# Cross-attention with layer norm: the score maximum in two parts, the second O copy on VectorE, statistics and normalisation later

### What is the reference?

```python
qh = (q @ Wq.T).reshape(B, S, H, dh).transpose(0, 2, 1, 3)      # k, v alike, from the context
scores = jnp.einsum('bhqd,bhkd->bhqk', qh, kh) / math.sqrt(dh)
scores = jnp.where(mask_pad == 0, NEG, scores)
scores = jnp.tril(scores)
scores = jnp.where(scores == 0, NEG, scores)
attw = jax.nn.softmax(scores, axis=-1)
out = jnp.einsum('bhqk,bhkd->bhqd', attw, vh)
out = out.transpose(0, 2, 1, 3).reshape(B, S, E)
out = out @ Wo.T + bo
return layer_norm(out + res, gamma, beta)
```

### What does the change do?

The maximum of a step is taken in two instructions: columns 0 to 1023 as soon as the first two strips of scores are there (a semaphore of its own, s_early), columns 1024 to 3071 when all are; a tensor_tensor joins the two, and TensorE waits for this result. The second O copy of a step goes from ScalarE to VectorE, ahead of the bias. Statistics and aggregation of batch b-3 stand together behind the nonzero test of the batch's first step; before, the statistics stood in the second step of the batch before and the aggregation behind the maximum. ScalarE's normalisation goes behind the exponential of the second step. On GpSimd the bias row is added in the second step rather than the first, scale and shift come behind the triangles, and gamma and beta half a batch later; the last steps are arranged to match.

```diff
--- before.py
+++ after.py
@@ -80,7 +80,7 @@
         s_copy = two("s_copy", [P, SW], BF16)
         all_nonzero = sb("all_nonzero", [P, SW], BF16)
         one_col, total, count_copy = sb("one_col", [P, 1], BF16), sb("total", [1, 1]), sb("count_copy", [1, 512])
-        gmax_p, bias = two("gmax_p", [P, 1]), two("bias", [P, 1])
+        gmax_p, gmax, bias = two("gmax_p", [P, 2]), two("gmax", [P, 1]), two("bias", [P, 1])
         upper, warm = sb("upper", [P, P]), sb("warm", [P, P])
         o_sb = two("o_sb", [P, G, S])
         den_c, rden = sb("den_c", [P, T, HEADS]), sb("rden", [P, T, HEADS])
@@ -304,7 +304,7 @@
         s_ones, s_ok, s_okt, s_allok, s_flag = sems("s_ones", "s_ok", "s_okt", "s_allok", "s_flag")
         s_warm, s_odd, s_late, s_act_warm, s_last_o, s_upper, s_tri_dve, s_count, s_total = sems(
             "s_warm", "s_odd", "s_late", "s_act_warm", "s_last_o", "s_upper", "s_tri_dve", "s_count", "s_total")
-        s_gamma6, s_beta6 = sems("s_gamma6", "s_beta6")
+        s_gamma6, s_beta6, s_early, s_gmax = sems("s_gamma6", "s_beta6", "s_early", "s_gmax")
         s_wq1, s_wk1, s_q0, s_k0, s_q0p, s_k0p, s_oa, s_ob = sems("s_wq1", "s_wk1", "s_q0", "s_k0", "s_q0p", "s_k0p", "s_oa", "s_ob")
         act_warm = sb("act_warm", [P, 1])
         s_last_aT, s_last_aTc, s_last_y, s_last_st, s_last_agg, s_last_var, s_last_rstd, s_last_g, s_last_z, s_last_out = sems(
@@ -444,18 +444,19 @@
 
             for m in range(M):
                 b, j = m // 2, m % 2
-                if j == 0 and has(b - 1):
+                if j == 0 and has(b - 4):
+                    times_gamma(b - 4)
+                    plus_beta(b - 4)
+                if j == 1 and has(b - 1):
                     add_bias(b - 1)
-                if m == M - 2:
+                if m == M - 1:
                     add_bias(L)
+                    times_gamma(L - 3)
+                    plus_beta(L - 3)
+                    scale_and_shift(L - 2)
+                triangles(m)
                 if j == 0 and has(b - 3):
                     scale_and_shift(b - 3)
-                if j == 1 and has(b - 3):
-                    times_gamma(b - 3)
-                    plus_beta(b - 3)
-                if m == M - 1:
-                    scale_and_shift(L - 2)
-                triangles(m)
             times_gamma(L - 2)
             plus_beta(L - 2)
             p = (L - 1) % 2
@@ -522,7 +523,7 @@
                 after(pe, s_exp, 2 * m - 1)
                 early_keys(0, slice(0, 2))
                 late_keys(2)
-                early_keys(1, slice(0, 2))
+                early_keys(1, slice(0, 2)).then_inc(s_early, 1)
                 late_keys(3).then_inc(s_late, 1)
                 after(pe, s_exp, 2 * m)
                 early_keys(2, slice(0, 1))
@@ -538,8 +539,8 @@
                     pe.wait_ge(s_const, 1)
                     pe.wait_ge(s_k0, 2)
                 after(pe, s_oa, m)
-                pe.wait_ge(s_max, m + 1)
-                nc.tensor.transpose(max_ps, gmax_p[m % 2][:, 0:1].broadcast_to([P, P]), ident[:, :]).then_inc(s_tr, 1)
+                pe.wait_ge(s_gmax, m + 1)
+                nc.tensor.transpose(max_ps, gmax[m % 2][:, 0:1].broadcast_to([P, P]), ident[:, :]).then_inc(s_tr, 1)
 
             def pv_early(n, o):
                 g, p, m = n % G, n // G % 2, n // 2
@@ -799,9 +800,10 @@
                     else:
                         take_v(b + 1, A)
                 take_o(2 * m - 2, O_ps[0], s_oa)
-                take_o(2 * m - 1, O_ps[1], s_ob)
                 exp(m, 0)
                 exp(m, 1)
+                if j == 1 and m < M - 1 and has(b - 3):
+                    normalise(b - 3)
                 if m == 1:
                     take_v(1, A)
                 if j == 0 and b < L:
@@ -824,12 +826,27 @@
 
         @block.vector
         def _(dve):
-            def score_max(m):
-                dve.wait_ge(s_s, m + 1)
-                after(dve, s_zero, m - 1)
+            def score_max(m, rest):
+                part = slice(1024, SW) if rest else slice(0, 1024)
+                if rest:
+                    dve.wait_ge(s_s, m + 1)
+                else:
+                    dve.wait_ge(s_early, m + 1)
+                    after(dve, s_zero, m - 1)
+                    after(dve, s_gmax, m - 1)
+                nc.vector.tensor_scalar(s_copy[m % 2][:, part], s_ps[:, :, :].rearrange("p a n -> p (a n)")[:, part], SCALE, None,
+                                        ALU.mult, ALU.max, accum_out=gmax_p[m % 2][:, rest:rest + 1]).then_inc(s_max, 1)
+
+            def score_gmax(m):
+                dve.wait_ge(s_max, 2 * m + 2)
                 after(dve, s_tr, m - 1)
-                nc.vector.tensor_scalar(s_copy[m % 2][:, :], s_ps[:, :, :].rearrange("p a n -> p (a n)"), SCALE, None,
-                                        ALU.mult, ALU.max, accum_out=gmax_p[m % 2][:, :]).then_inc(s_max, 1)
+                nc.vector.tensor_tensor(gmax[m % 2][:, :], gmax_p[m % 2][:, 0:1], gmax_p[m % 2][:, 1:2], ALU.max).then_inc(s_gmax, 1)
+
+            def take_ob(m):
+                b, g = (2 * m - 1) // G, (2 * m - 1) % G
+                dve.wait_ge(s_pv, 2 * m)
+                after(dve, s_t, (b - 1) * T)
+                nc.vector.tensor_copy(o_sb[b % 2][:, g, :], O_ps[1]).then_inc(s_ob, 1)
 
             def score_bias(m):
                 dve.wait_ge(s_tr, m + 1)
@@ -837,7 +854,7 @@
                 nc.vector.tensor_reduce(bias[m % 2][:, :], max_ps, AX_X, ALU.max, negate=True).then_inc(s_bias, 1)
 
             def score_nonzero(m):
-                dve.wait_ge(s_max, m + 1)
+                dve.wait_ge(s_max, 2 * m + 2)
                 after(dve, s_zero, m)
                 nc.vector.tensor_tensor(all_nonzero[:, :], s_copy[m % 2][:, :], all_nonzero[:, :],
                                         ALU.logical_and).then_inc(s_zero, 1)
@@ -906,15 +923,20 @@
             dve.wait_ge(s_ones, 4)
             for m in range(M):
                 b, j = m // 2, m % 2
-                score_max(m)
-                if j == 0 and has(b - 3):
-                    aggregate(b - 3)
-                elif m == M - 1:
+                score_max(m, 0)
+                score_max(m, 1)
+                score_gmax(m)
+                if m > 0:
+                    take_ob(m)
+                if m == M - 1:
                     statistics(L - 2)
                 score_bias(m)
                 if m == M - 1:
                     aggregate(L - 2)
                 score_nonzero(m)
+                if j == 0 and has(b - 3):
+                    statistics(b - 3)
+                    aggregate(b - 3)
                 if m == M - 2:
                     take_den(L - 1, 0)
                     divide(L - 1, 0)
@@ -925,7 +947,6 @@
                 elif m < M - 1:
                     if j == 1 and has(b - 2):
                         add_residual(b - 2, A)
-                        statistics(b - 2)
                     if has(b - 1):
                         take_den(b - 1, j)
                         divide(b - 1, j)
```

### What did one profiled run look like?

The page is one execution under the profiler, slowest core; times in us unless marked ns, Lnnn a source line. Parts: engine busy times, 40 slices in busy tenths (PEclk is TensorE's granted clock), DMA queues, the critical chain, the costliest instruction groups (busy, mean ns, idle before and its releaser), DMA issues.

```text
span 168.0 us, 3270 instructions
## 1 busy us (share of the span) xinstructions
PE 144.2 (86%) x1231; PEld 96.1 (57%) x1231; DVE 121.9 (73%) x187; ACT 91.0 (54%) x123; POOL 82.2 (49%) x128
## 2 busy tenths in 40 slices
PE   7898979995999999999999999999999776587611
PEld 7766646663666666656665666666666454363500
DVE  6166564868465898689968896789678987576593
ACT  1327373757249364957395738682878272374300
POOL 5001408050805054874487458746774707989230
PEclk9999999999699999999999999999999999879985
DMA  4895000500060003202230213010101000010203
GB/s 134 271 245 194 4 0 0 187 4 0 0 187 4 2 2 119 72 0 66 89 100 0 66 54 134 4 62 16 47 4 62 2 4 0 2 62 0 66 0 125
DMA packets 10815, 10.05 MB, mean 60 GB/s; under 512 B 680, under 2 KB 10800, under 8 KB 10800
## 3 DMA queue, kind: packets, MB, share of 16 engines
q1 hardware_dynamic: 9440, 9.05, 17.2%
q10 hardware_dynamic: 1360, 0.79, 1.6%
HBM read 7.74 MB, written 2.10 MB: 59 GB/s over the span
## 4 chain that ended last, share of the span: by engine, by line
PE 66%; DVE 10%; ACT 8%; POOL 7%; issue 7%; DVEq 0%; POOLq 0%; ACTq 0%
PE m_ps L479 18%; PE m_ps L548 9%; PE m_ps L497 8%; PE s_ps L507 8%; PE m_ps L576 5%; PE s_ps L513 4%; PE m_ps L555 4%; ACT prob L745 4%; POOL prob L384 3%; PE s_ps L582 3%; ACT o_sb L752 3%; PE m_ps L568 2%; DVE stats L885 2%; POOL xbo L405 2%; DVE y L880 2%
## 5 line engine op out<-in xcount | busy, mean ns | idle before, releaser
L831 DVE TENSOR_SCALAR_CACHE_REDUCE s_copy<-s_ps 128x3072 bf16<-128x3072 f32 x16 | 53.7, 3354 | 16.8 <-PE s_ps L507 16.8
L384 POOL TENSOR_SCALAR_AFFINE_SELECT prob<-prob 128x512 f32<-128x512 f32 (+1 forms) x47 | 35.5, 784 | 54.3 <-ACT prob L745 54.3
L745 ACT ACTIVATE prob<-s_ps,bias 128x2048 f32<-128x2048 f32 (+1 forms) x32 | 47.5, 1537 | 4.0 <-DVE bias L837 4.0
L507 PE MATMUL s_ps<-qz,kT_b 32*128 32x256 f32 (+1 forms) x192 | 32.6, 492 | 2.2 <-ACT prob L745 1.6
L842 DVE TENSOR_TENSOR all_nonzero<-s_copy,all_nonzero 128x3072 bf16<-128x3072 bf16 x16 | 27.9, 1747 | 0.0
L548 PE MATMUL m_ps<-prob,v 128*32 128x256 f32 x240 | 19.7, 398 | 4.6 <-POOL prob L384 3.2
L507 PEld LDWEIGHTS s_ps<-qz,kT_b 32*128 32x128 f32 x192 | 16.0, 189 | 13.3 <-ACT prob L745 7.6
L513 PE MATMUL s_ps<-qz,kT_b 32*128 32x256 f32 x128 | 23.0, 435 | 0.1
L752 ACT COPY o_sb<-m_ps 128x256 f32<-128x256 f32 x30 | 11.2, 372 | 12.2 <-PE m_ps L555 12.2
L479 PE MATMUL m_ps<-xT_b,wq 128*128 128x256 f32 x64 | 16.3, 395 | 1.3 <-ACT o_sb L752 1.2
L497 PE MATMUL m_ps<-wv,cT_b 128*128 128x256 f32 x64 | 15.9, 392 | 0.4 <-ACT o_sb L752 0.2
(11 more groups left out here) (89 smaller groups left out, 179.3 us busy)
## 6 DMA issues: line engine op xcount, KB each, us to landing
xT_b<-in_xT_dram SPq DMA_DIRECT2D x8, 256.0 KB, 3.5
cT_b<-in_cT_dram SPq DMA_DIRECT2D x8, 256.0 KB, 3.6
x_b<-in_x_dram SPq DMA_DIRECT2D x8, 256.0 KB, 3.0
out_dram<-z SPq DMA_DIRECT2D x6, 256.0 KB, 2.1
wq<-in_WqT_dram ACTq DMA_DIRECT2D x2, 128.0 KB, 4.2
wk<-in_WkT_dram ACTq DMA_DIRECT2D x2, 128.0 KB, 4.5
wv<-in_WvT_dram ACTq DMA_DIRECT2D x1, 256.0 KB, 4.5
wo<-in_WoT_dram SPq DMA_DIRECT2D x1, 256.0 KB, 4.1
```

The source lines that it names most:

```text
L384: pool.affine_select(out=diag, in_=diag, compare_op=ALU.is_ge, fill=0.0, base=0, pattern=[[0, n] for n in free] + [[1, P]], channel_multip ...
L507: return nc.tensor.matmul(s_ps[:, EARLY_BANK[strip], at:at + (heads.stop - heads.start) * S], kT_b[p][rows, j, 0:P], qz[p][rows, j, heads, ...
L745: nc.scalar.activation(prob[m % 2][:, part], s_ps[:, :, :].rearrange("p a n -> p (a n)")[:, part], ACT.Exp, bias=bias[m % 2][:, :], scale= ...
L831: nc.vector.tensor_scalar(s_copy[m % 2][:, :], s_ps[:, :, :].rearrange("p a n -> p (a n)"), SCALE, None, ALU.mult, ALU.max, accum_out=gmax ...
```

### How fast was the old version?

| | |
|---|---|
| median of 3 runs | 169.6 us (169.35 to 170.57) |
| the profiled execution | 169.82 us, span 168.0 us |
| TensorE matmul, busy | 144.2 us (86%) |
| VectorE | 121.9 us (73%) |
| ScalarE | 91.0 us (54%) |
| GpSimd | 82.2 us (49%) |
| L831, maximum over 3072 columns, 16 of them | 3354 ns each |
| L842, nonzero test, 16 of them | 1747 ns each |
| L384, triangles, 47 of them | 784 ns each |
| longest wait of the whole run | GpSimd L384 for ScalarE L745, 54.3 us in 14 waits |

### What happened to the run time?

Run time went up by 0.72%.

The changed kernel takes 171.08 us (median of 11 runs, 169.53 to 171.97) against 169.73 us (169.35 to 170.7) for the kernel before; the ratio is 1.0072, 95% interval 1.0045 to 1.0099: it is 0.7% slower. Its profiled execution took 171.9 us with a span of 170.1, near the upper end of its runs, so its trace shows about 0.8 us more loss than the median.

A forecast was written before the change was run, and what follows sets the result against it. The prediction took TensorE to bound the middle and the gain to lie at the end: 2.4 us off the end, 0.2 lost before it, giving 167.5 us, range 165.8 to 169.7.

The forecast's parts named there:

- The middle is bound by TensorE's order, and an earlier maximum buys nothing there.: Middle steps: TensorE is busy nine tenths of nearly every slice; a maximum ready 0.5 to 0.9 us earlier gains nothing.
- The O copy on VectorE holds back every second exponential by 0.1 us.: Middle steps: the copy, about 0.43 us on VectorE, stands ahead of the bias; about half the exponentials move back 0.1 us.
- the middle as a whole stayed within half a microsecond: Middle of the run: the copy's delay and the statistics' gain together change it by no more than half a microsecond.
- the statistics' new place: Each batch: leaving the statistics out of the stretch ahead of the division gives back about 0.1 us.
- The triangles of step 14 come earlier, and with them the next product and the last exponential.: Near the end: triangles near 137.4 us instead of 142.34, next product near 143.0 (144.74), last exponential near 145.9 (147.71).
- the late statistics and aggregation of batch 4 delay the last scores: Near the end: the late statistics of batch 4 delay the last scores by 0.5 us.
- The last triangles start near 149 us.: Last step: triangles, held until 151.41 us by GpSimd's normalisation work before, start near 149.
- The strongest way to the other side: VectorE's extra work, the copy and a late context load cost 3 us over 14 steps; end returns 1.5; kernel 171.3 us.

### Why was the prediction wrong?

The forecast was 167.5 us, a gain of 1.3%; measured was 171.08 us, a loss of 0.7%. The main cause of the loss is the end: from the start of the last exponential to the end of the span the changed kernel takes 22.91 us against 20.29 before. There GpSimd adds two bias rows and applies gamma and beta of batch 4 ahead of the last triangles (142.48 to 149.64 us without a gap), and TensorE, which waits 2.53 us for the triangles, runs its next products at half clock. With that work alone moved behind the triangles, or into the step before, the same stretch took 20.20 us and the kernel 168.75. The second cause is the O copy on VectorE: with that copy alone back on ScalarE the kernel took 169.80 us.

- **The middle is bound by TensorE's order, and an earlier maximum buys nothing there.** Right: with one maximum of 3072 columns again, exponentials 5 to 13 took 68.93 us instead of 69.05. It does not hold for the last batch, where TensorE waits for the maximum: in step 14 for 0.34 us with the split and for 0.59 without it. In step 15 it waits 0.73 us with the split and 0.72 without, because the instruction that joins the two maxima takes 0.75 us there instead of 0.16. The whole kernel with one maximum took 173.26 us; its clock is low for longer at the end, for a reason that stays open.

- **The O copy on VectorE holds back every second exponential by 0.1 us.** The mechanism was right and the size too small. From the transpose that spreads the maximum to the exponential it takes 0.79 us with the copy and 0.66 to 0.69 without, in both steps of a batch. With the copy back on ScalarE the kernel took 169.80 us, 1.3 less, and the stretches between exponentials became shorter all through the run. The kernel before with the copy alone on VectorE took 170.94, 1.2 to 1.4 more; 0.6 us of that lay in the middle, and another 0.6 was a longer stretch of low clock before the last exponential. That the middle as a whole stayed within half a microsecond (exponential 0 to 13: 113.63 us against 113.13) was right, but only because something else gives about as much: without the copy and without the wait for a context load, exponentials 5 to 13 take 68.0 us against 68.8 before. The forecast had 0.1 us a batch for the statistics' new place; the rest of the change gives 0.2, and which part of it does was not tried apart.

- **The triangles of step 14 come earlier, and with them the next product and the last exponential.** Right in kind, smaller in size. The triangles start at 138.57 us instead of 142.34. The forecast for them, 137.4, was too early already by the trace before: the exponential's first half, for which they wait, starts there at 135.90 and takes 1.97 us. It did no harm, as the next product does not wait for them now. This product is released by the attention copy as forecast, at 143.88 us instead of the forecast 143.0: the late statistics and aggregation of batch 4 delay the last scores, which start 4.02 us behind exponential 14 instead of 3.11, so by 0.9 us and not 0.5. Exponentials 13 to 15 are 18.78 us apart instead of 20.25: 1.5 us gained, where the forecast had 1.8 (145.9 instead of 147.71) on top of what the middle loses. From that product to the last exponential it takes 3.31 us against 2.97 before: TensorE's 0.73 us wait for the join of the two maxima takes back more than the full clock gives there.

- **The last triangles start near 149 us.** This is the step that failed: they start at 151.98. I counted 3.1 us from the last exponential to these triangles; it takes 4.79. I counted the work that GpSimd loses before the triangles of step 14 and not what it takes on before those of step 15. The diff gives the last step two bias rows, not one: the one of batch 6, which comes by the general rule of the second step, and that of batch 7. They take 2.79 us. Gamma and beta follow, and scale and shift after them, so that the triangles start 4.79 us behind the start of the last exponential, against 3.70 before. With the bias rows, gamma and beta moved away it was 3.70 us again.

- **Not in the sum: instructions of GpSimd and VectorE beside each other.** One of the two beta additions of the last step, beside VectorE's nonzero test, took three times as long as the others. The line of these additions in the trace of the kernel before and then in that of the changed kernel, minimum, median and maximum in ns, first and last start in us:

```profile
L428 POOL TENSOR_TENSOR z<-z,beta_b x12: 722/727/732, 74.1 to 155.0; 128x256 f32<-128x256 f32 x12
```

```profile
L428 POOL TENSOR_TENSOR z<-z,beta_b x12: 724/729/2242, 82.3 to 155.5; 128x256 f32<-128x256 f32 x12
```

The long one ends at 149.64 us, behind the nonzero test, which reads two SBUF tensors from 147.23 to 149.06. The Trainium skill, SBUF — State Buffer, section "Who interferes with whom", says that a VectorE instruction with two SBUF inputs contends with a GpSimd instruction that reads SBUF; by that rule, the trace agrees, with 2242 ns against 729. The change did not create this contention: in the kernel before, the first instruction of scale and shift (128 x 2) stands beside the same test and takes 1.64 us instead of 0.22, and with the bias rows, gamma and beta moved away it took 1.63. This is the likely reason that the triangles came only 1.1 us earlier there. The join of the two maxima, which the change adds, meets it from VectorE's side: 0.75 us beside the products with gamma, 0.74 beside the bias rows where these had been moved to step 14, 0.16 where GpSimd was idle.

- **Not in the sum: the clock.** TensorE did nothing from 150.15 to 152.68 us, and from 153 to 156 us the granted clock was 0.54 and 0.50, the lower of its two levels, 1.2 GHz. The products that count nonzero scores took 2.34 us against 1.24 at full clock. With ten more products that only keep TensorE busy in that wait and nothing else changed, the clock stayed at 1.00 and the end was 1.5 us shorter; the kernel took 169.72 us. The Trainium skill, TensorE: Matmul & The Clock Gate, section "What's actually happening", says that the throttled state is the default and that activity releases it; the trace agrees in that filling the wait kept the clock. The kernel before had a low clock too, from 145 to 149 us, behind its own wait of 3.20 us: one group of eight products ahead of its last exponential took 1.13 us where the same one took 0.64 in the changed kernel. So the traces show the low clock ahead of the last exponential in the kernel before and behind it in the changed one, each time behind TensorE's longest wait of that stretch.

- **The strongest way to the other side** was put at 171.3 us, close to the measured time, by VectorE's extra work and a late context load. Half of it was so: with the copy back on ScalarE the kernel was 1.3 us faster, and the later load of the context of batch 6 put exponentials 9 and 10 0.4 us further apart than those of other batches (9.12 against 8.73). That the end would give back 1.5 us was not: it gained 1.5 us up to the last exponential and lost 2.6 behind it. That the number came so close is chance in part.

The trace adds up so: start 0.45 us (arrival of the first loads, not of the change), middle 0.5, up to the last exponential -1.5, late triangles 1.1, clock 1.5: 2.05 us, and the spans differ by 2.1. With the bias rows, gamma and beta moved from ahead of the last triangles and the copy back on ScalarE the kernel takes 167.15 us, 1.3% less than before. It stays open why the kernel with one maximum has the low clock for longer, and why it loses another microsecond in the runs that were not profiled.

### What carries over to other kernels?

Where work on a helper engine is moved later, list what stands ahead of the last piece that the main engine waits for, with every general rule of the loop applied to the last iteration; here one row too many came in that way. An operation moved to the engine that makes the next critical value costs its time there, however much idle time that engine has on average: put it behind that value (not tried here) or leave it. That holds for its neighbour on GpSimd too: a tiny instruction that makes the critical value can take several times its length beside one of GpSimd, so look at the longest of its durations and not only at the median. A wait of TensorE shortly before a chain of dependent products can cost more than its own length, so look at the granted clock behind each wait, and try filling it.

### What did the runs show of the hardware?

- A copy of 128 x 256 fp32 from PSUM to SBUF takes 0.42 us on VectorE and 0.37 on ScalarE.
- A maximum with copy over 3072 columns takes 3.35 us; in parts of 1024 and 2048 it takes 1.21 and 2.28, and joining them 0.16, but 0.75 in the last step of the changed kernel, where gamma was being applied on GpSimd, and 0.74 in step 14 where two bias rows had been moved beside it.
- A GpSimd tensor_scalar of 128 x 2 takes 0.22 us, and 1.64 beside VectorE's test of 128 x 3072 with two SBUF inputs, in the kernel before; an addition of 128 x 256 takes 0.73, and 2.24 beside that test.
- TensorE behind a wait of 2.53 us had half clock in the changed kernel; behind a wait of 1.44 us, with GpSimd's bias rows, gamma and beta moved away, it kept full clock, and so it did with ten more products filling the wait of 2.53 us.
- Runs of one kernel differ in their mean clock: with TensorE kept busy at the end, three took 168.8 to 169.0 us at 0.99 and four 170.1 to 170.4 at 0.974 to 0.975. The order is not strict: two at 0.973 took 169.4 and 169.8.
